# The attention exponential read from PSUM with the row maximum as bias, the row sum from the same instruction

## The edit

ScalarE reads the scores where they lie in PSUM, one instruction for each of the 8 sequences of a bank (128 rows by 64 keys), 16 in a step in place of 2. The bias is the row's maximum times minus the scale, and each instruction also gathers its rows' sums. VectorE's subtraction and its sum over the rows are gone; one small instruction multiplies all 16 maxima by minus the scale, and it waits for both banks' maxima.

```diff
--- before.py
+++ after.py
@@ -163,9 +163,8 @@
             "scores_ready",
             "masked",
             "row_max",
-            "shifted",
+            "row_shift",
             "exp_done",
-            "row_sum",
             "row_inv",
             "probs_ready",
             "pt_ready",
@@ -731,8 +730,14 @@
                     act.activation(scores_t[:, 2 * d:2 * d + 2, :].rearrange("p b n -> p (b n)"), scores[:, d, :], ACT.Copy)\
                         .then_inc(a["scores_t_out"], 1)
                 for hp in range(2):
-                    act.wait_ge(a["shifted"], s * 2 + hp + 1)
-                    act.activation(probs[:, hp], probs[:, hp], ACT.Exp, scale=SCALE).then_inc(a["exp_done"], 1)
+                    act.wait_ge(a["row_shift"], s + 1)
+                    if not first:
+                        act.wait_ge(a["row_inv"], s * 2)
+                    for b in range(HB):
+                        last_exp = act.activation(probs[:, hp, b, :], scores[:, hp, b * S:(b + 1) * S], ACT.Exp,
+                                                  bias=row_max_sb[:, hp, b:b + 1], scale=SCALE,
+                                                  accum_out=row_sum_sb[:, hp, b:b + 1])
+                    last_exp.then_inc(a["exp_done"], 1)
                 act.wait_ge(a["vt_ready"], s + 1)
                 if layer_of(a):
                     act.activation(v_t[:], bank(h, 0), ACT.Copy).then_inc(a["vt_out"], 1)
@@ -1124,18 +1129,10 @@
                         dve.wait_ge(a["masked"], s * 2 + hp + 1)
                     dve.tensor_reduce(row_max_sb[:, hp, :], scores[:, hp, :].rearrange("p (b k) -> p b k", k=S), AX.X, ALU.max)\
                         .then_inc(a["row_max"], 1)
-                for hp in range(2):
-                    dve.wait_ge(a["row_max"], s * 2 + hp + 1)
-                    if not first:
-                        dve.wait_ge(a["pt_ready"], s * 2)
-                    dve.tensor_tensor(probs[:, hp], scores[:, hp, :].rearrange("p (b k) -> p b k", k=S),
-                                      row_max_sb[:, hp, :].unsqueeze(2).broadcast_to([P, HB, S]), ALU.subtract)\
-                        .then_inc(a["shifted"], 1)
+                dve.wait_ge(a["row_max"], s * 2 + 2)
+                dve.tensor_scalar(row_max_sb[:], row_max_sb[:], -SCALE, None, ALU.mult).then_inc(a["row_shift"], 1)
                 for hp in range(2):
                     dve.wait_ge(a["exp_done"], s * 2 + hp + 1)
-                    dve.tensor_reduce(row_sum_sb[:, hp, :], probs[:, hp], AX.X, ALU.add).then_inc(a["row_sum"], 1)
-                for hp in range(2):
-                    dve.wait_ge(a["row_sum"], s * 2 + hp + 1)
                     if not first:
                         dve.wait_ge(a["probs_ready"], s * 2)
                     dve.reciprocal(row_inv_sb[:, hp, :], row_sum_sb[:, hp, :]).then_inc(a["row_inv"], 1)
```

## The program it belongs to

```python
# layer 0 (bias on q, k, v; no mask)
scores = jnp.einsum('blkgd,bmkd->bkglm', q, k) * scale      # scale = 1/sqrt(128)
attn = jax.nn.softmax(scores, axis=-1)
o = jnp.einsum('bkglm,bmkd->blkgd', attn, v).reshape(B, L, NHEAD * HDIM)
...
# layer 1 (rotary q and k, mask)
scores = jnp.einsum('bhqd,bhkd->bhqk', q, k) / jnp.sqrt(jnp.float32(D))
scores = jnp.where(mask == 0, jnp.float32(-1000000000.0), scores)
attn = jax.nn.softmax(scores, axis=-1)
x = jnp.einsum('bhqk,bhkd->bhqd', attn, v)
```

## The kernel as it stood

| | |
|---|---|
| time, median of 3 runs | 1312.42 us (1311.81 to 1312.64) |
| the profiled execution's own time | 1312.32 us |
| its span | 1310.8 us |
| PE busy | 1201.2 us, 92% |
| DVE busy | 759.9 us, 58% |
| ACT busy | 432.0 us, 33% |
| POOL busy | 405.5 us, 31% |
| chain that ended last | PE 82%, DVE 13%, ACT 2% |
| exponential (L735) | 64 instructions, 633 ns each |

### Profiler output for the unedited kernel

One profiled execution on the slowest core, in us unless ns is written; L12 is line 12 of the kernel. 1 busy time (PEld: TensorE's weight loads), 2 busy tenths in 40 slices (PEclk: granted clock), 3 DMA queues, 4 the chain that ended last, 5 costly groups with the idle time before them and its releaser, 6 DMA issues.

```text
span 1310.8 us, 17567 instructions
## 1 busy us (share of the span) xinstructions
PE 1201.2 (92%) x6264; PEld 951.6 (73%) x6264; DVE 759.9 (58%) x1819; ACT 432.0 (33%) x756; POOL 405.5 (31%) x249
## 2 busy tenths in 40 slices
PE   5799999999999999999999999999999999996404
PEld 4678788888888888777778888888888888875201
DVE  7523333333333333385776666666666767678998
ACT  3352434343434343332332323122323232146304
POOL 6231313131313130150462525252535344220002
PEclk9899999999999999999999999999999999998757
DMA  7220202020101101020210110102020200000001
GB/s 233 81 73 9 73 8 72 8 72 8 62 18 40 40 20 53 1 65 1 79 62 22 39 42 15 65 2 78 0 80 0 80 0 34 1 2 1 0 0 64
DMA packets 45267, 52.55 MB, mean 40 GB/s; under 512 B 7216, under 2 KB 24752, under 8 KB 45232
## 3 DMA queue, kind: packets, MB, share of 16 engines
q1 hardware_dynamic: 44656, 51.81, 11.8%
q10 hardware_dynamic: 576, 0.28, 0.1%
HBM read 49.98 MB, written 2.10 MB: 40 GB/s over the span
## 4 chain that ended last, share of the span: by engine, by line
PE 82%; DVE 13%; ACT 2%; issue 1%; DMA 1%; POOL 1%; DVEq 0%; SPq 0%; ACTq 0%
PE ring L384 23%; PE ring L386 22%; PE ring L385 22%; PE ring L544 4%; PE scores L467 4%; DVE rot L1376 2%; DVE rot L1372 2%; PE scores L511 2%; PE scores L477 2%; DVE rot L1374 2%; PE ring L516 1%; DMA wq_raw<-in_wq 1%; PE scores L400 1%; POOL wo_lo L931 1%; DVE z_lo L1090 1%
## 5 line engine op out<-in xcount | busy, mean ns | idle before, releaser
L384 PE MATMUL ring<-wo_hi,o_hi 128*128 128x512 f32 x512 | 207.1, 404 | 3.1 <-POOL wo_lo L931 3.0
L384 PE MATMUL ring<-z_hi,wq_hi 128*128 128x512 f32 x512 | 204.1, 399 | 1.8 <-DVE z_lo L1090 1.8
L386 PE MATMUL ring<-z_hi,wq_lo 128*128 128x512 f32 x512 | 200.7, 392 | 0.0
L385 PE MATMUL ring<-z_lo,wq_hi 128*128 128x512 f32 x512 | 200.3, 391 | 0.0
L385 PE MATMUL ring<-wo_lo,o_hi 128*128 128x512 f32 x512 | 200.3, 391 | 0.0
L386 PE MATMUL ring<-wo_hi,o_lo 128*128 128x512 f32 x512 | 199.9, 390 | 0.0
L1111 DVE TENSOR_TENSOR x<-ring,x 128x512 f32<-128x512 f32 x128 | 88.4, 691 | 162.2 <-PE ring L386 162.0
L969 POOL TENSOR_TENSOR probs<-probs,row_inv_sb 128x512 f32<-128x512 f32 x64 | 65.6, 1046 | 346.7 <-DVE row_inv_sb L1141 346.7
L773 ACT ACTIVATE o_hi<-ring 128x512 fp32r<-128x512 f32 x128 | 71.2, 597 | 271.9 <-PE ring L544 271.9
L1150 DVE TENSOR_TENSOR probs_t_lo<-scores,probs_t_hi 128x512 fp32r<-128x512 f32 x64 | 41.2, 686 | 172.8 <-ACT probs_t_hi L752 172.1
L1156 DVE TENSOR_TENSOR o_lo<-ring,o_hi 128x512 fp32r<-128x512 f32 x128 | 83.8, 687 | 82.0 <-ACT o_hi L773 81.8
(11 more groups left out here) (248 smaller groups left out, 2149.8 us busy)
## 6 DMA issues: line engine op xcount, KB each, us to landing
wq_raw<-in_wq SPq DMA_DIRECT2D x16, 1024.0 KB, 7.0
wo_raw<-in_wo SPq DMA_DIRECT2D x16, 1024.0 KB, 5.3
x<-in_x SPq DMA_DIRECT2D x2, 1024.0 KB, 9.7
wk_raw<-in_wkv SPq DMA_DIRECT2D x8, 256.0 KB, 5.9
wv_raw<-in_wkv SPq DMA_DIRECT2D x8, 256.0 KB, 2.8
wk_raw<-in_wk SPq DMA_DIRECT2D x8, 256.0 KB, 7.4
wv_raw<-in_wv SPq DMA_DIRECT2D x8, 256.0 KB, 2.9
out_x<-x SPq DMA_DIRECT2D x8, 256.0 KB, 2.2
```

The source lines that it names most:

```text
L384: pe.matmul(dst, hi_a[c], hi_b[c], start=(c == 0), stop=False)
L385: pe.matmul(dst, hi_a[c], lo_b[c], start=False, stop=False)
L386: last = pe.matmul(dst, lo_a[c], hi_b[c], start=False, stop=stop and c == n - 1)
```

## Measured

Change in run time: +2.1%.

The changed kernel takes 1340.38 us (median of 4 runs, 1339.19 to 1340.96) against 1312.12 us before in the same comparison: ratio 1.0214, 95% interval 1.0197 to 1.0232. It is slower by about 2%; whether by more or less than 2% the interval leaves open. The forecast was 1374 us, 1354 to 1393 us. The direction and the places of the cost were right, the price of one ScalarE instruction pair was not, and the forecast change was 2.2 times too large (62 us for 28 us).

What follows compares the result with a forecast made beforehand. TensorE was taken to bound the kernel, with softmax in its shadow. Layer 1's middle steps 49 us, its first step 4.4 us and both last steps 8 us sum to 61 us, so 1374 us, range 1354 to 1393 us.

Steps and rivals of the forecast that it cites:

- the price of one ScalarE instruction pair: Softmax on ScalarE: a 128x64 exponential (0.248 us) plus accumulator read (0.190 us) taken as 0.43 us, 6.9 us for 16.
- What bounds the kernel, and what work is worth there: TensorE bounds where the change acts; work off VectorE gains nothing; what counts is whether the longer softmax way fits the shadow.
- Layer 0 free: Layer 0: slack of 7.8 us swallows the 4.4 us growth; ScalarE's copies of q and k start later but catch up.
- Layer 1: slack 0.9 us, 14 middle steps, then the first step: Layer 1: TensorE waits 3.5 us in each of 14 middle steps, 49 us; the first step, without slack, 4.4 us.
- two small terms: Way from row maximum to reciprocal: one small VectorE instruction, about 0.15 us, and a last reciprocal, about 0.2 us.
- the lowest price that the forecast's range allowed: Low end of the range for one exponential-and-read pair: at 0.36 us the sum is about 45 us.
- The last steps: Last step of each layer: 24 products instead of 60 as a shadow, about 4 us each, 8 us.
- The other side: Reads overlap the next exponential, pair 0.2 us, way grows under 0.9 us, time stays 1312 us; within 0.2%: chance 0.03.

## Afterwards

### Why the prediction was right in its mechanism and wrong in its size

**Main cause.** The kernel is slower because in layer 1 VectorE reads the next step's q and k only behind the two reciprocals, and this reading now starts 5.3 us behind the last row maximum instead of 2.8 us, 2.5 us later, while TensorE's output projection, which needs four of the five products read, had a slack of 0.95 us. In the 14 middle steps (all but the layer's first and last) that makes about 1.6 us each, 22 of the 28 us. With the first two products read ahead of the reciprocals, and all else as changed, the kernel took 1318.01 us for 1340.38 us, and its middle steps were again as long as before the change, 33.67 us.

**What bounds the kernel, and what work is worth there.** The forecast said that TensorE bounds it and that taking work off VectorE gains nothing by itself. The runs agree: VectorE lost 66 us of work, and the time rose by 28 us; with the change in layer 0 alone it lost 30 us, and the time did not fall.

**Layer 0 free.** The forecast said that the slack there swallows the longer way and that ScalarE's copies of q and k catch up. Right: with the change in layer 0 alone the kernel took 1313.37 us, 1.3 us more than before, and in its trace that lies in the layer's last step; the steps before it kept their 33.67 us. In the trace of the changed kernel the probabilities of a middle step still came 5.8 us before TensorE used them.

**Layer 1: slack 0.9 us, 14 middle steps, then the first step.** Right as a mechanism: TensorE waits 14 times ahead of the output projection for VectorE's reading, 19.0 us in all. Wrong in size: 3.5 us a step were forecast, 1.6 us came. For the first step, which has no slack, 4.4 us were forecast and 3.3 us came: 2.5 us by the longer wait, 0.85 us because TensorE's next 24 products ran at a granted clock of 0.50, for 0.77 before. The step behind it then grew by 0.9 us only, as it no longer had as much slow clock to pay (its scores took 2.42 us for 3.09 us). The forecast had no term for the clock; over the two steps it makes 0.2 us.

**The step that failed: the price of one exponential with its accumulator read.** The forecast took 0.43 us for the pair, made of a mean duration of 0.248 us for a 128x64 exponential and 0.190 us for a read, laid end to end. Timeline of ACT after the change, two pairs in a row, start and duration:

```profile
1039.34 0.30 ACT L737 ACTIVATE probs<-scores,row_max_sb 128x64 f32<-128x64 f32 x1
1039.54 0.20 ACT L737 ACTIVATION_READ_ACCUMULATOR probs<-scores,row_max_sb 128x1 f32 x1
1039.63 0.31 ACT L737 ACTIVATE probs<-scores,row_max_sb 128x64 f32<-128x64 f32 x1
1039.83 0.20 ACT L737 ACTIVATION_READ_ACCUMULATOR probs<-scores,row_max_sb 128x1 f32 x1
```

The durations, 0.30 and 0.20 us, sum to 0.50 us, but the pairs start 0.29 us apart: 0.20 us from exponential to read, 0.09 us from read to the next exponential. Each shown duration runs into the next instruction's. So the two instructions do not stand end to end, they overlap. Sixteen pairs were 4.6 us, not 6.9 us. The forecast's two small terms, 0.35 us together, were too low: the rest of the way from the last row maximum to the reading of q was 0.68 us (5.31 less 4.63 us). The way grew by 2.5 us, not 4.4 us, and 0.29 us a pair lies below 0.36 us, the lowest price that the forecast's range allowed. With 2.5 us in the forecast's own arithmetic the middle steps come to 14 x 1.6 = 22 us, and with 2.5 us for the first step that is 25 us without the two last steps.

The trace of the kernel before already showed such an overlap. The six 128x64 exponentials behind the 0.248 us stand there in three lone pairs, two instructions merged in a row; start and time from the first's start to the second's end:

```profile
1226.41 0.40 ACT L866 ACTIVATE rot<-rot 128x64 f32<-128x64 f32 x2
```

Two of 0.248 us end to end would be 0.50 us; in 0.40 us they start about 0.15 us apart, an estimate from these two numbers. These have no row of biases and read SBUF. The changed kernel's exponentials cost more: without the sums gathered, 16 were 3.16 us, 0.198 us each, so 0.20 us is the price of the exponential and the read adds 0.09 us.

The Trainium skill, "ScalarE: Activation LUTs", section "What ACT_TABLE_LOAD costs", gives an ACTIVATE whose bias is one value per row read from memory (a pointer) as about 280 ns and 0.833 ns an element, and says that back-to-back ACTIVATEs overlap by about 93 ns. By that an instruction of 64 elements shows 333 ns, and they stand 240 ns apart, an estimate from that page. The traces show durations on either side of that (0.30 to 0.41 us with the sums gathered, 0.31 to 0.43 us without) and a closer spacing, 198 ns, for these that read PSUM. The Trainium skill, "Perfetto Trace Analysis", section "Optimizing Scalar/DVE Operations", has ScalarE's cost of access as about 93 ns from SBUF and 51 ns from PSUM; 42 ns less would make it 198 ns, an estimate again, and the measured spacing is the same. No run here read the same scores from SBUF with the same bias, so that PSUM is the reason is not shown.

**The last steps.** The last step of each layer projects no next q and k, so less work hides the softmax. The forecast gave it 4 us in each layer; 1.4 us came in layer 0 and about 1.9 us in layer 1. The cause is the same price, and a term that the forecast left out. Timeline of POOL in layer 1's last step, before and after:

```profile
1156.35 2.05 POOL L969 TENSOR_TENSOR probs<-probs,row_inv_sb 128x512 f32<-128x512 f32 x2 [3.42 <-DVE row_inv_sb L1141]
```

```profile
1182.85 1.04 POOL L974 TENSOR_TENSOR probs<-probs,row_inv_sb 128x512 f32<-128x512 f32 x1 [3.69 <-DVE row_inv_sb L1138]
1185.21 1.04 POOL L974 TENSOR_TENSOR probs<-probs,row_inv_sb 128x512 f32<-128x512 f32 x1 [1.32 <-DVE row_inv_sb L1138]
```

Before, both banks' multiplications stood behind the second reciprocal; now the first bank's is over before it, and only 1.04 of 2.05 us is left behind. Counted from the step's start (1145.32 and 1171.55 us) the probabilities are ready after 13.1 us before and 14.7 us now, 1.6 us later and not 2.5 us. TensorE waits 1.32 us of that. In layer 0's last step the probabilities come 2.4 us later (11.5 us behind the step's start before, 13.9 us now), but TensorE had some slack there: it waits 0.48 us for them and 0.60 us for v's low part.

**The other side.** The strongest way to no change was a pair at 0.2 us, with the read hidden. The pair was at 0.29 us; the read is not hidden, since leaving it out shortened the middle steps' waits from 1.4 to 0.6 us. At 0.2 us a pair the way would have been 16 x 0.2 + 0.68 = 3.9 us and grown by 1.1 us, an estimate from the measured 5.31 and 0.29 us: just over the slack of 0.95 us, so some 0.1 us in each middle step, and the first step has no slack at all. The other side's price would thus have given a little over 1312 us. No run shows it; the kernel without the reads, at 0.198 us an exponential, has VectorE's sum of 0.69 us in the way instead and took 1330.18 us.

That ScalarE's 512 small instructions slow TensorE by reading PSUM beside it is ruled out as a cause of note: they were all there in the kernel that reads two products early (1318.01 us), with middle steps of the old length, and half of them in the kernel with the change in layer 0 alone (1313.37 us).

### What to carry to other kernels

Price a train of small instructions by the spacing of their starts in an unbroken run, not by the sum of the shown durations, nor by busy time over count where the run is short (the three lone pairs give 0.20 us by that, and stood about 0.15 us apart); for a pair on 64 elements the shown durations summed to 0.50 us and the spacing was 0.29 us. Where an engine in program order stands behind a result, look at what it does next: here the cost was not in the softmax, whose result had slack in every middle step, but in the reading of q and k that VectorE had queued behind it. Splitting one wide instruction into many to save another engine's pass stays free only if the whole way, from the last input to the last output, fits the slack, and where that engine does not bound the kernel it gains nothing even then (1313.37 us in layer 0 alone, for 1312.07 us). Where the way doesn't fit, the order behind it can be changed: two products moved into the idle time gave back 22 of 28 us.

### What the runs showed of the hardware beyond that

In one uninterrupted run of 16 pairs the shown durations grow while the spacing stays at 0.29 us: the first exponential shows 0.31 us and the sixteenth 0.40 us, the reads 0.19 and 0.29 us. The mean of a group (350 and 244 ns on the page) thus holds time in which the next instruction was already running, and is no price: the first pairs of a run show less at the same spacing. What makes them grow is open; no run here was made for it.
